# Second attention of a two-layer kernel: three score banks, one bank for all small products, 9-column output turns, interleaved score and maximum products

## The diff under test

- Scores rotate through three banks and not two. `tail` is gone; `side` takes five tasks per entry in turn: the output's turn, the turn back, the maxima, the output projection, the values. Each waits until the one ahead of it has been read out.
- The output's turn, two groups of four full 128-column turns, becomes one group of eight products against only the nine used columns of each 32 in the identity (36 columns each), and the two `normalise` steps become one.
- The two score products and the two maximum products of a step are issued alternately.
- The projection of q and k moves from step 12 to step 11, its read-out by ScalarE stays behind step 12, and by VectorE moves to step 13. Other small tasks change their steps, too.
- For the first entry, the adding of the experts' rows and the normalising move from GpSimd to VectorE, and the reciprocal root goes ahead of the next gathers. Four constant blocks (`fresh`) are copied before the loop for the first four entries.

```diff
-STEP_X, STEP_QK = 8, 12
+STEP_X, STEP_QK = 8, 11
...
+SIDE_STEPS = (("turn", -1, 4), ("back", -1, 7), ("m", 1, 9), ("out", -1, 11), ("v", 3, 14))
...
-    work, scores, wide, tail, side = banks[0:3], banks[3:5], banks[5], banks[6], banks[7]
+    work, scores, wide, side = banks[0:3], banks[3:6], banks[6], banks[7]
...
+        for n in range(SETS1):
+            make_fresh(n)
...
         for b in range(-4, B + 1):
+            if b == -3:
+                norm(0)
             if exists(b + 4):
                 fetch(b + 4, 0, 0)
...
+                if h == 8 and exists(b - 1):
+                    turned_output(b - 1)
...
-                if h == STEP_QK and exists(b + 3):
+                if h == STEP_QK + 1 and exists(b + 3):
                     high_qk(b + 3)
...
+        def add_experts(j):
+            for k in range(TOP):
+                for i in range(2):
+                    x, to = tile(j, i), 2 * j + i
+                    dve.wait_ge(fetched[2 * k + i], 16 * (j + 1))
+                    if k:
+                        dve.wait_ge(added_first, i + 1)
+                    ins = d.scalar_tensor_tensor(x, rows[:, k, i, :], weight[:, k, to:to + 1], x, ALU.mult, ALU.add)
+                    ins.then_inc(added if k else added_first, 1)
...
+        def normalise(b):
+            dve.wait_ge(side_full, beside("turn", b))
+            bank = side[:, 0:2 * H1 * (DH1 + 1)].rearrange("p (h c) -> p h c", c=DH1 + 1)
+            chain.link(d.reciprocal(rec[:, :], bank[:, :, DH1]))
+            d.tensor_tensor(o[:, :, :].rearrange("p t (h d) -> p (t h) d", d=DH1), bank[:, :, 0:DH1],
+                            rec[:, :].unsqueeze(2).to_broadcast([P, 2 * H1, DH1]), ALU.mult).then_inc(side_done, 1)
...
                 if s == 1 and exists(b + 3):
                     moments(b + 3)
+                    if b + 3 == 0:
+                        norm(0)
                 if s == 4 and exists(b - 1):
-                    normalise(b - 1, 0)
+                    normalise(b - 1)
...
-                if s == STEP_QK and exists(b + 3):
+                if s == STEP_X and exists(b + 3):
+                    low_x(b + 3)
+                if s == 12 and exists(b - 1):
+                    residual(b - 1)
+                if s == STEP_QK + 2 and exists(b + 3):
                     low_qk(b + 3)
...
+        def score_and_max(b, s):
+            j, h = max_at(b, s)
+            products = [[], []]
+            if exists(b):
+                n = H1 * b + s
+                if s == 0:
+                    pe.wait_ge(m_moved, 16 * (b + 1))
+                if n >= 3:
+                    pe.wait_ge(prob_ready, n - 2)
...
             for c in range(2):
+                if exists(b):
+                    ins = t.matmul(scores[n % 3][:, S * c:S * c + S], score[:, 1, P * c:P * c + P], score[:, 0, :],
+                                   start=True, stop=True)
...
+                if exists(j):
+                    ins = t.matmul(bank[:, S * c:S * c + S], most[:, 0, P * c:P * c + P], most[:, 1, :],
+                                   start=True, stop=True)
...
-        def turn_output(b, i):
...
+        def turn_output(b):
+            pe.wait_ge(oT_ready, NG1 * b + NG1)
+            free_side("turn", b)
+            used = ident[:, :].rearrange("p (i c) -> p i c", c=32)[:, :, 0:DH1 + 1]
+            width = PG1 * (DH1 + 1)
+            for i in range(2):
+                for g in range(NG1):
+                    at_ = (NG1 * i + g) * width
+                    ins = t.matmul(side[:, at_:at_ + width], oT[:, b % 2, g, P * i:P * i + P], used,
+                                   start=True, stop=True)
+            ins.then_inc(side_full, 1)
```

More of the change, by code:

```diff
@@ L1422, in ring_order, with emptied_order, numbered, moved_by @@
                 yield "qk", b + 3, 0
-RING1 = {task: n for n, task in enumerate(t for t in ring_order() if 0 <= t[1] < B)}
-SIDE1 = {task: n for n, task in enumerate((kind, j) for b in range(-4, B + 1) for kind, j in (("m", b + 1), ("v", b + 3))
-                                          if 0 <= j < B)}
+def emptied_order():
+    for b in range(-4, B + 1):
+        for s in range(H1):
+            yield "max", *max_at(b, s)
+            if s == STEP_X:
+                yield "x", b + 3, 0
+            if s == STEP_QK + 2:
+                yield "qk", b + 3, 0
+def numbered(order):
+    return {task: n for n, task in enumerate(task for task in order if 0 <= task[1] < B)}
+SIDE_STEPS = (("turn", -1, 4), ("back", -1, 7), ("m", 1, 9), ("out", -1, 11), ("v", 3, 14))
+FILLED1, EMPTIED1 = numbered(ring_order()), numbered(emptied_order())
+PLACES1 = list(FILLED1)
+SIDE1 = numbered((kind, b + later) for b in range(-4, B + 1) for kind, later, s in SIDE_STEPS)
+def moved_by(j):
+    return 16 * (SETS1 + (SPREADS - 1) * (j + 1) + max(0, j + 1 - SETS1))
 def attention1_constants(nc, chain, minus_half, qk, va, fresh):
@@ L1459, in attention1 @@
     oT = sb("oT", [P, 2, NG1, S], FP32)
-    rec = sb("rec4", [P, 2, H1], FP32)
+    rec = sb("rec4", [P, 2 * H1], FP32)
     o = sb("o4", [P, 2, D], FP32)
@@ L1471, in attention1 @@
     fetched, added, bo_added = [sem(f"fetched{i}") for i in range(4)], sem("added"), sem("bo_added")
+    added_first = sem("added_first")
     var_ready, rstd_ready, xn_ready = sem("var4"), sem("rstd4s"), sem("xn4s")
@@ L1475, in attention1, with filled, emptied, beside @@
     side_full, side_done = sem("side_full4"), sem("side_done4")
-    m_ready, m_turned, m_moved = sem("m_ready4"), sem("m_turned4"), sem("m_moved4")
+    m_ready, m_moved = sem("m_ready4"), sem("m_moved4")
     scores_full, prob_ready = sem("scores_full4"), sem("prob_ready4")
     pv_full, oT_ready = sem("pv_full4"), sem("oT_ready")
-    tail_full, tail_done, oT2_ready = sem("tail_full"), sem("tail_done"), sem("oT2_ready")
     def exists(b):
         return 0 <= b < B
-    def ring(kind, j, i=0):
-        return RING1[kind, j, i]
+    def filled(kind, j, i=0):
+        return FILLED1[kind, j, i] + 1
+    def emptied(kind, j, i=0):
+        return EMPTIED1[kind, j, i] + 1
+    def beside(kind, j):
+        return SIDE1[kind, j] + 1
     def bank_of(kind, j, i=0):
-        return work[RING1[kind, j, i] % 3]
+        return work[FILLED1[kind, j, i] % 3]
     def tile(b, t):
@@ L1497, in move_maxima @@
         def move_maxima(j):
-            sp.wait_ge(m_turned, j + 1)
+            sp.wait_ge(side_done, beside("m", j))
             sp.dma_start(qk[3::16, j % SETS1, :, 0, :], m_rows[:, :]).then_inc(m_moved, 16)
@@ L1509, in move_qk, with make_fresh @@
             sp.dma_start(qk[2::4, n, :, 0, :], high[:, 0, :]).then_inc(qk_moved, 16)
-            sp.wait_ge(work_done, ring("qk", j) + 1)
+            sp.wait_ge(work_done, emptied("qk", j))
             sp.dma_start(qk[1::4, n, :, 0, :], low[:, 0, :]).then_inc(qk_moved, 16)
             sp.dma_start(qk[2::4, n, :, 1, :], low[:, 1, :]).then_inc(qk_moved, 16)
+        def make_fresh(n):
+            sp.dma_start(qk[3::16, n, :, :, :], fresh[:, :, :]).then_inc(qk_moved, 16)
+        for n in range(SETS1):
+            make_fresh(n)
         for b in range(-4, B + 1):
@@ L1518, in _ @@
                 move_qk(b + 3)
-        sp.wait_ge(qk_moved, 16 * SPREADS * B)
+        sp.wait_ge(qk_moved, moved_by(B - 1))
         sp.wait_ge(m_moved, 16 * B)
@@ L1548, in norm @@
             g.tensor_tensor(rstd[:, :], var_eps[:, :], minus_half[:, :], ALU.pow).then_inc(rstd_ready, 1)
+            if j == 0:
+                return
             pool.wait_ge(rstd_ready, j + 1)
-            if j > 0:
-                pool.wait_ge(work_full, ring("x", j - 1) + 1)
+            pool.wait_ge(work_full, filled("x", j - 1))
             for t in range(2):
@@ L1565, in _ @@
                 fetch(b + 4, 0, 1)
-            if exists(b + 3):
+            if 0 < b + 3 < B:
                 norm(b + 3)
@@ L1572, in _ @@
                 add_bo(b + 3)
-            if exists(b + 4):
+            if 0 < b + 4 < B:
                 add_experts(b + 4)
@@ L1580, in high_x @@
         def high_x(j):
-            act.wait_ge(work_full, ring("x", j) + 1)
+            act.wait_ge(work_full, filled("x", j))
             s.activation(xT[:, 0, :], bank_of("x", j)[:, 0:S], ACT.Copy, scale=XS).then_inc(x_high, 1)
         def high_qk(j):
-            act.wait_ge(work_full, ring("qk", j) + 1)
+            act.wait_ge(work_full, filled("qk", j))
             if j > 0:
-                act.wait_ge(qk_moved, 16 * SPREADS * j)
+                act.wait_ge(qk_moved, moved_by(j - 1))
             s.activation(high[:, :, :], bank_of("qk", j)[:, :].rearrange("p (j s) -> p j s", j=2),
@@ L1591, in values @@
         def values(j):
-            act.wait_ge(side_full, SIDE1["v", j] + 1)
+            act.wait_ge(side_full, beside("v", j))
             if j >= SETS1:
@@ L1598, in turned_maxima @@
         def turned_maxima(j):
[L1599 removed]
+            act.wait_ge(side_full, beside("m", j))
             if j > 0:
                 act.wait_ge(m_moved, 16 * j)
```

(107 more changed lines are left out.)

5 lines of the change are left out of this document (2 added, 3 removed).

## What the kernel has to compute

```
def _mha(x, Wq, bq, Wk, bk, Wv, bv, Wo, bo):
    q = jnp.einsum('bse,hde->bhsd', x, Wq) + bq[None, :, None, :]
    k = jnp.einsum('bse,hde->bhsd', x, Wk) + bk[None, :, None, :]
    v = jnp.einsum('bse,hde->bhsd', x, Wv) + bv[None, :, None, :]
    scores = jnp.einsum('bhsd,bhtd->bhst', q, k) / jnp.sqrt(jnp.asarray(D, x.dtype))
    w = jax.nn.softmax(scores, axis=-1)
    o = jnp.einsum('bhst,bhtd->bhsd', w, v)
    ...
    return o @ Wo.T + bo
...
x = x + _L0_ffn_ref(_layernorm(x, axis=-1), ...)
x = x + _L1_attn_ref(_layernorm(x, axis=-1), ...)
x = x + _L1_ffn_ref(_layernorm(x, axis=-1), ...)
```

## The kernel as it stood

| what | value |
|---|---|
| time, median of 3 | 1182.74 us (1181.63 to 1186.28) |
| profiled execution, its own time / span | 1186.65 us / 1185.0 us |
| busy over the whole span: TensorE, VectorE, ScalarE, GpSimd | 81%, 69%, 58%, 42% |
| granted TensorE clock, mean | 0.909 of full speed |
| `exp` (L1611), 256 of 605 ns | 150.2 us busy, idle before 56.3 us, of it 51.5 waiting for the scores (L1785) |
| `maximum` (L1678), 256 of 684 ns | 165.6 us busy, idle before 19.0 us, of it 17.9 waiting for L1795 |
| second attention, 800 to 830 / 830 to 860 / 860 to 890 us: granted clock | 0.58 / 0.50 / 0.61 |
| the same, 890 to 1070 us | 1.00 |

### Its profile

How to read it: one execution, slowest core, us unless ns; L and a number is a source line. 1 busy time by engine, 2 the same in 40 slices (tenths; PEclk the granted TensorE clock), 3 DMA queues, 4 the chain that set the end, 5 groups by cost and what they waited for, 6 DMA issues and landing times. The chain is left out here.

```text
span 1185.0 us, 26335 instructions
## 1 busy us (share of the span) xinstructions
PE 957.6 (81%) x9024; PEld 690.2 (58%) x9024; DVE 823.3 (69%) x1931; ACT 688.1 (58%) x1320; POOL 501.5 (42%) x608
## 2 busy tenths in 40 slices
PE   4888998998989898974068898891898888888497
PEld 3677887887878787864026665660244444443255
DVE  4666678787788788744157777761769999982385
ACT  3676665665656565640036667660257777776285
POOL 3354344647474645563330110016756666610141
PEclk9799999999999999997569999995559999998599
DMA  8333332112121122101042332101111111110012
GB/s 182 75 80 74 78 75 48 44 43 53 41 57 43 48 45 51 45 16 38 8 130 72 109 103 71 54 32 46 52 35 45 50 50 49 49 32 2 0 28 45
DMA packets 104561, 65.09 MB, mean 55 GB/s; under 512 B 17684, under 2 KB 100085, under 8 KB 104465
## 3 DMA queue, kind: packets, MB, share of 16 engines
q1 hardware_dynamic: 88384, 45.59, 15.7%
q0 software_dynamic: 5760, 13.02, 3.5%
q10 hardware_dynamic: 10320, 5.24, 1.6%
HBM read 29.43 MB, written 18.87 MB: 41 GB/s over the span
## 5 line engine op out<-in xcount | busy, mean ns | idle before, releaser
L432 POOL TENSOR_TENSOR prob_l<-prob,prob_h 128x512 f16<-128x512 f32 x128 | 148.4, 1160 | 199.4 <-ACT prob_h L522 157.8
L1611 ACT ACTIVATE prob<-bank 128x512 f32<-128x512 f32 x256 | 150.2, 605 | 56.3 <-PE bank L1785 51.5
L1678 DVE TENSOR_REDUCE stat<-bank 128x2 f32<-128x512 f32 x256 | 165.6, 684 | 19.0 <-PE bank L1795 17.9
L965 PE MATMUL bank<-u_out,o 128*128 128x128 f32 x1024 | 138.3, 279 | 6.7 <-DVE X L693 6.5
L519 ACT ACTIVATE prob<-bank,mask 128x512 f32<-128x512 f32 x128 | 88.1, 688 | 89.5 <-PE bank L920 88.1
L651 DVE TENSOR_TENSOR q<-bank,q 128x512 f16<-128x512 f32 x128 | 87.8, 687 | 71.4 <-ACT q L510 70.6
L965 PEld LDWEIGHTS bank<-u_out,o 128*128 128x128 f32 x1024 | 127.0, 195 | 9.9 <-DVE X L693 8.1
L1785 PE MATMUL bank<-qk 32*128 32x256 f16 x512 | 96.7, 290 | 22.8 <-ACT prob L1611 21.3
L920 PE MATMUL bank<-q,xk 128*128 128x256 f16 x768 | 106.8, 276 | 2.8 <-DMA q<-m_neg 2.8
L1795 PE MATMUL bank<-qk 32*128 32x256 f16 x512 | 90.1, 297 | 12.3 <-DMA qk<-low 6.0
L656 DVE TENSOR_REDUCE stat<-bank 128x4 f32<-128x512 f32 x128 | 86.6, 687 | 15.7 <-PE bank L899 14.2
(11 more groups left out here) (229 smaller groups left out, 2561.5 us busy)
## 6 DMA issues: line engine op xcount, KB each, us to landing
comb<-xs SPq DMA_DIRECT2D x128, 64.0 KB, 2.1
comb<-rows SPq DMA_DIRECT2D x128, 64.0 KB, 2.3
slots<-zeros ACTq DMA_DIRECT2D x5, 1024.0 KB, 5.7
x_raw<-slots SPq DMA_DIRECT2D x8, 640.0 KB, 5.7
w_raw<-in_w SPq DMA_DIRECT2D x8, 512.0 KB, 3.7
expert_out<-y POOLq DMA_DIRECT2D x16, 256.0 KB, 4.0
rows<-xs SPq DMA_DIRECT2D x64, 32.0 KB
w_raw<-in_w SPq DMA_DIRECT2D x32, 64.0 KB, 3.6
```

The costliest lines, as they stand in the source:

```text
L432: g.tensor_tensor(prob_l[:, u % 2, :], prob[:, u % 2, :], prob_h[:, u % 2, :], ALU.subtract).then_inc(low_ready, 1)
L965: last = t.matmul(proj[:, P * tile:P * tile + P], o[:, h, P * tile:P * tile + P], u_out[:, h, :], start=(h == 0), stop=(h == H0 - 1))
L1611: s.activation(prob[:, h % (2 * PG1), :], scores[h % 2][:, :], ACT.Exp, scale=SM1).then_inc(prob_ready, 1)
L1678: d.tensor_reduce(stat[:, j % 2, h % PG1, h // PG1, :], bank_of("max", j, h)[:, :].rearrange("p (t k) -> p t k", t=2), AX.X, ALU.max).then ...
```

## Expected

The prediction took VectorE and TensorE as jointly binding the second attention's steady stretch (27.01 and 26.77 of 30 us busy). Savings of 9 us there and 5 us at the start, together 14 us, gave 1169 us, range 1158 to 1181.

## On the chip

Run time went up by 4.8%.

The changed kernel takes 1241.93 us (median; 1235.44 to 1246.37), against 1184.51 us for the kernel before in the same comparison: a ratio of 1.0481, 95% interval 1.0415 to 1.0546. The profiled execution took 1246.37 us, span 1244.5 us, with a mean granted clock of 0.869 (before 0.909).

A forecast was written before the change was run, and what follows sets the result against it.

The forecast's parts named there:

- TensorE loses some output-turn columns: Second attention, output's turn: TensorE has fewer columns to stream, counted as a small gain without a size of its own.
- the clock was taken as given: Second attention's steady stretch: engine busy times were read at the full clock, with no term for a change of clock.
- VectorE's wait of 0.69 us per entry for the read-out of q and k: Second attention: VectorE waits 6.9 us over 10 entries for ScalarE; moving its part one step later should remove most.
- the 9 us forecast for the steady stretch: Second attention: each entry 0.75 us shorter, over about 12 entries in steady state, saves 9 us.
- The start: 5 us forecast: First entry's chain: ending about 4 us earlier, plus about 1 us from the constant block copied ahead.
- as forecast (about 4): First entry: additions and normalising on VectorE, with no gathers between, end the chain about 4 us earlier.
- The way to a slower kernel that the prediction named: Shared bank holds TensorE five times per entry, 2.7 us against 1.6 idle; about 1191 us; chance of slower 0.11.
- The remark that issuing scores and maxima alternately would bring little: Second attention: interleaving the score and maximum products should bring little by itself; no size was given.

## Review

### Why the prediction was wrong

**The main cause.** The prediction was 1169 us; the changed kernel took 1241.93. The cause is the new turn of the output: 16 fp32 products that stream 36 columns each, in one block of 2 us per entry, bring the granted TensorE clock of the second attention down from 1.00 to between 0.71 and 0.89 in the 30 us stretches from 890 to 1070 us, and the time per entry rises from 15.16 to 18.76 us. With the turn put back as transposes and the rest of the change left in (the small tasks behind it in the shared bank moved by one step), the kernel took 1184.46 us, 0.9997 (0.996 to 1.0033) of the time before. With the turn alone put into the kernel before it took 1277.44 us.

**The step that failed: "TensorE loses some output-turn columns".** The prediction counted the new turn as a small gain on TensorE. Fewer columns are streamed, but the work is not smaller: eight transposes, 0.66 us per four, became 16 products in the trace, 1.98 us in all. An fp32 product of the program stands in the trace as two and a transpose as one, and every product still loads 128 columns of weights. The median load is 192 ns, with 36 streamed columns and with 128 alike. The Trainium skill, page "TensorE: Matmul & The Clock Gate", section "LDWEIGHTS (loading the stationary operand)", has the load's time follow the stationary operand's columns. The trace agrees as far as the streamed width goes, by the 192 ns at both widths, but not that those columns alone set the time: the transposes, too, loaded 128 columns, at a median of 141 ns.

**The second, hidden step: the clock was taken as given.** The prediction summed durations of a stretch with a clock of 1.00 and did not ask whether the change would keep it. In the kernel before with the turn alone changed, the clock went to 0.50 at the end of a 36-column block and stayed there for 13.7 us; a group of 16 products with the values took 1.94 us behind it, against 1.07 ahead. Two properties of the block act together; taking away either one shortens the time, and only taking away both brings it back:

- Few columns. With the turn alone changed, streaming 128 columns per product in the same block (2.05 against 1.97 us) took 1234.02 us instead of 1277.44: more work, 43 us less.
- One block. With 128 columns and two groups of eight (1.16 us each) instead of one of 16, the time was 1181.86 us, level with the kernel before, and the clock 1.00 throughout the steady stretch. With 36 columns in two groups, no run was below 1215 us.

The traces show the two at different places. With 36 columns in two groups, all five falls of the clock between 890 and 1070 us come 0.3 to 0.8 us behind the end of a group. With 128 columns in one block, none of the four falls comes there: each comes 4.0 to 5.9 us later, during a wait of TensorE of 0.77 us for VectorE's maxima or up to 1.6 us behind it. The changed kernel has both kinds: of eleven falls between 890 and 1100 us, seven lie within 0.7 us of the block's end, and four lie 4.5 to 5.2 us behind it, during or just behind a wait of TensorE of 1.7 us for VectorE's maxima.

So 16 products and their weight loads cost next to nothing at the full clock; it is the clock that costs. The Trainium skill, page "TensorE: Matmul & The Clock Gate", section "HAM oscillation — how this bites in real kernels", describes a clock that falls with every turn of a loop, and puts it down to waits in which TensorE is idle. The traces here agree on the oscillation, and the later kind of fall does come at waits; but with the turn alone changed TensorE was busy all through the 1.97 us ahead of the fall at 945.8 us, and streaming more columns in a block of the same length took the falls at the block away, so idle waits alone do not describe it. Nor does a wait of such a length suffice: with the transposes TensorE waited 11 times, up to 0.8 us each, for VectorE's read-out of q and k between 890 and 1060 us, at a clock of 1.00. That the single block acts through the waits that follow it is therefore likely but not shown; no run took these waits away and left the block.

**VectorE's wait of 0.69 us per entry for the read-out of q and k: removed, and given back.** The prediction counted most of it as saved. It fell from 6.9 to 0.0 us in 150 us, but with the turn as transposes and everything else changed, the wait before the maxima rose from 5.1 to 16.9 us. With 160 maxima where 162 stood, the 9 us forecast for the steady stretch were 0. A wait moved off one line appeared before another.

**The start: 5 us forecast, none arrived.** The first entry was normalised earlier (817.76 instead of 820.40 us, though the stage began 1.7 us later), so this link shrank by 4.3 us, as forecast (about 4). But GpSimd still adds and normalises the following entries, and the third entry's transposition began at 845.97 us instead of 845.64, the first exponential at 856.1 instead of 853.8. Only the first link of a chain that others pace was shortened.

**The way to a slower kernel that the prediction named was right in sign and wrong in mechanism.** It held that the shared bank would stop TensorE five times per entry, 1191 us. With six tasks in that bank and the turn as transposes, the kernel took 1184.46 us. The remark that issuing scores and maxima alternately would bring little was not tested by itself: undoing it in the changed kernel gained 12 us of 57, and left in with the transposes it did no measurable harm. Moving VectorE's read-out of q and k one step earlier brought the changed kernel to 1207.08 us at the median, with runs from 1202.62 to 1237.34. But with the transposes both were left in and cost nothing measurable, so neither is a cause without the new turn; that the unstable clock amplifies them fits these runs and was not shown separately.

### What to carry to other kernels

Where a profile shows TensorE near its full clock in a tight pipeline, ask of every change to its small products how many columns it streams and how long it runs in one block, and not only how many columns the result needs. Cutting streamed columns while the weight loads stay can cost more than it saves, as here. If such products must come in, neither spreading them over the steps nor streaming more columns was enough alone here, only both together; so read the granted clock by windows after each, and what TensorE did just ahead of every fall. And before a wait is counted as a gain, look at what the other engine will do with the time.

### What was not expected of the hardware

- Doing more work made the kernel faster: 128 instead of 36 streamed columns took 43 us off (1277.44 to 1234.02 us), at the same number of products and nearly the same length of block (1.97 and 2.05 us).
- The clock fell at two kinds of places: at the end of a group of 36-column products, during which TensorE was busy (0.3 to 0.8 us behind it in all five falls with two groups), and, with 128 columns in one block, only 4 to 6 us behind the block, at a wait of TensorE of 0.77 us.
- A stretch at the lower clock shows TensorE busier, not idler: 29.34 of 30 us busy with 204 products at 0.50, against 27.60 us with 332 products at 1.00, in the same execution.
- An fp32 product appears as two products and two weight loads (256 for the 128 of the program), an fp32 transpose as one (128 for 128), so replacing the one by the other doubles the loads.
